# Graph network, one core: selected tiles prepared one chunk earlier, selection from the second pair on, node table split two units a chunk

### What is the reference?

```python
x = layernorm(x + L0(x, src, dst, etype, norm, ...))          # 6250 x 128
# L1, 100000 edges:
x_src = h[src]; x_dst = h[dst]
e = (x_dst - x_src) @ theta.T + x_src @ phi.T                 # = A[dst] + B[src]
e = relu(bn(e, g0, b0))
e = relu(bn(e @ fc1.T, g1, b1))
agg = segment_sum(e, dst) / max(count(dst), 1)
x = layernorm(x + relu(agg + h))
```

### Which lines change?

The preparation of a pair's selected tiles (load of the source numbers, spread, codes, the first two batches of comparisons) moves into the last chunks of the pair before. Selection starts with the second pair instead of the third. So that the table is whole in time, two units are split in a chunk instead of one, in two PSUM banks (4 and 5) instead of one.

```diff
-    FIRST_PICK = 2
+    FIRST_PICK = 1
...
+        def prepares(g, h, use):
+            return h == 1 and not (isinstance(use, int) and not FIRST_PICK <= use + 1 < ODD)
-        def picked_batches(g, h, use, k):
+        def summed_batches(g, h, use, k):
...
+        def compared_batches(g, h, use, k):
+            if prepares(g, h, use) and k == CPG - 1:
+                return 0, 1
+            if not picking(g, h, use):
+                return ()
+            return {1: (2,), 2: (3, 4), 3: (5,), 4: (6, 7), 5: (8,), 6: (9,)}.get(CPG * h + k, ())
...
-        def unit_of(g, k):
-            return CPG * g + k if isinstance(g, int) and CPG * g + k < NBU else None
+        def units_of(g, k):
+            return range(2 * (CPG * g + k), min(2 * (CPG * g + k) + 2, NBU)) if isinstance(g, int) else ()
         def unit_bank(u):
-            return PS[:, 5, 0:len(real_windows(u)) * D].rearrange("p (w d) -> p w d", d=D)
+            return PS[:, 4 + u % 2, 0:len(real_windows(u)) * D].rearrange("p (w d) -> p w d", d=D)
...   (SyncE, load_windows)
-                    if picking(g, h, use) and h == 0:
-                        load_pick(use)
+                    if prepares(g, h, use):
+                        load_pick(use + 1)
...
-                        if isinstance(g, int) and (g, k) == (2 * FIRST_PICK - 1, 0):
+                        if isinstance(g, int) and (g, k) == (0, 3):
                             store_picks()
...   (TensorE)
-            def pick_rows_of(b):
+            def sum_picks(b, spread):
                 if b == 0:
                     take(pe, pick_copied)
                 take(pe, pick_oh_ready)
+                if spread:
+                    spread_picks()
...
-                        if picking(g, h, use) and h == 0 and k == 0:
-                            spread_picks()
...
                             pe.wait_ge(tab_ready, NBU)
-                        for b in picked_batches(g, h, use, k):
-                            pick_rows_of(b)
+                            spread_picks()
+                        for b in summed_batches(g, h, use, k):
+                            sum_picks(b, b == NBATCH - 1 and prepares(g, h, use))
...   (ScalarE)
             def unit_high_part(u):
-                if u >= 1:
-                    act.wait_ge(tab_ready, u)
+                if u >= 2:
+                    act.wait_ge(tab_ready, u - 1)
...
-                    if picking(g, h, use) and h == 0 and k == 0:
+                    if prepares(g, h, use) and k == CPG - 1 and not (isinstance(use, int) and use < FIRST_PICK):
                         code_picks()
                     take(act, look_done)
...
+                    if prepares(g, h, use) and k == CPG - 1 and isinstance(use, int) and use < FIRST_PICK:
+                        code_picks()
...   (VectorE; units_of in place of unit_of on every engine)
-                        if isinstance(g, int) and (g, k) == (1, 1):
+                        if isinstance(g, int) and (g, k) == (0, 1):
                             split_picks()
-                        for b in picked_batches(g, h, use, k):
-                            pick_hots(b)
...
-                        if u is not None:
+                        for u in units_of(g, k):
                             unit_rest_part(u)
+                        for b in compared_batches(g, h, use, k):
+                            pick_hots(b)
```

More of the change, by code:

```diff
@@ L449, in picks @@
             return picking(g, h, use) and h == 1 and k == CPG - 1
-        def picked_batches(g, h, use, k):
+        def prepares(g, h, use):
+            return h == 1 and not (isinstance(use, int) and not FIRST_PICK <= use + 1 < ODD)
+        def summed_batches(g, h, use, k):
             if not picking(g, h, use):
                 return ()
-            at_c = CPG * h + k
-            return {0: (0,), 1: (1, 2), 2: (3,), 3: (4, 5), 4: (6,), 5: (7, 8), 6: (9,)}.get(at_c, ())
+            return {0: (0,), 1: (1, 2), 2: (3,), 3: (4, 5), 4: (6,), 5: (7, 8), 6: (9,)}.get(CPG * h + k, ())
+        def compared_batches(g, h, use, k):
[4 more added lines that the diff above has]
+            return {1: (2,), 2: (3, 4), 3: (5,), 4: (6, 7), 5: (8,), 6: (9,)}.get(CPG * h + k, ())
         def swept_tiles(g, h, use, k):
@@ L708, in one @@
                             further_windows(sp, reach, further)
-                        u = unit_of(g, k)
-                        if u is not None and u >= 2:
-                            load_unit(u)
-                        if isinstance(g, int) and (g, k) == (2 * FIRST_PICK - 1, 0):
+                        for u in units_of(g, k):
+                            if u >= 2:
+                                load_unit(u)
+                        if isinstance(g, int) and (g, k) == (0, 3):
                             store_picks()
-                by_pairs(sp, NG, one, head=FIRST_PICK)
+                by_pairs(sp, NG, one, head=FIRST_PICK, tail=1)
             sp.wait_ge(widest_c_known, 1)
@@ L1040, in one @@
                             pe.wait_ge(tab_ready, NBU)
-                        for b in picked_batches(g, h, use, k):
-                            pick_rows_of(b)
-                by_pairs(pe, NG, one, head=FIRST_PICK)
+                            spread_picks()
+                        for b in summed_batches(g, h, use, k):
+                            sum_picks(b, b == NBATCH - 1 and prepares(g, h, use))
+                by_pairs(pe, NG, one, head=FIRST_PICK, tail=1)
             pe.wait_ge(widest_c_known, 1)
```

### What did one profiled run look like?

One profiled execution on the slowest core, in us unless ns is written; L12 is line 12 of the kernel. 1 busy time (PEld: TensorE's weight loads), 2 busy tenths in 40 slices (PEclk: granted clock), 3 DMA queues, 4 the chain that ended last, 5 costly groups with the idle time before them and its releaser, 6 DMA issues. The chain is left out here.

```text
span 2613.8 us, 47710 instructions
## 1 busy us (share of the span) xinstructions
PE 2119.0 (81%) x13270; PEld 1646.8 (63%) x13271; DVE 1527.0 (58%) x3250; ACT 692.1 (26%) x1175; POOL 1543.9 (59%) x1693
## 2 busy tenths in 40 slices
PE   4766676767676668588898988989889899999997
PEld 3766676766676667345555555555555444999996
DVE  5433344334433446676666666666666788677776
ACT  3211111111111114421111111111111576344444
POOL 6777777777777772777766766666675000950002
PEclk9989888888888889578898989989899899999998
DMA  4222222222222223644433334333343785244442
GB/s 108 73 65 71 71 63 73 71 63 71 72 64 71 63 59 93 201 150 140 134 121 121 123 133 134 120 120 123 126 141 115 260 306 190 98 147 147 154 146 82
DMA packets 133157, 306.23 MB, mean 117 GB/s; under 512 B 34875, under 2 KB 83812, under 8 KB 115296
## 3 DMA queue, kind: packets, MB, share of 16 engines
q1 hardware_dynamic: 77040, 155.43, 18.2%
q0 software_dynamic: 47936, 98.17, 14.4%
q10 hardware_dynamic: 8112, 51.91, 5.0%
HBM read 241.95 MB, written 63.42 MB: 117 GB/s over the span
## 5 line engine op out<-in xcount | busy, mean ns | idle before, releaser
L770 POOL DMA_INDIRECT G<-in_x,srcT x782 | 746.0, 954 | 246.2 <-issue 180.1
L785 POOL DMA_INDIRECT G<-btab,srcT x716 | 675.5, 943 | 347.5 <-issue 197.6
L869 PE MATMUL PS<-BIG,G 128*128 128x192 f32 x1564 | 355.2, 380 | 268.4 <-PEq L36 268.4
L992 PE MATMUL PS<-BIG,ACC 128*128 128x384 bf16 x2112 | 412.2, 356 | 104.6 <-PEq L36 104.6
L869 PEld LDWEIGHTS PS<-BIG,G 128*128 128x128 f32 x1564 | 297.7, 220 | 300.3 <-issue 299.6
L992 PEld LDWEIGHTS PS<-BIG,ACC 128*128 128x128 bf16 x2112 | 212.5, 104 | 259.9 <-issue 155.8
L1146 ACT ACTIVATE BIG<-PS 128x768 f32<-128x768 f32 x196 | 158.5, 809 | 787.0 <-ACTq L36 787.0
L1461 DVE TENSOR_TENSOR ACC<-ACC,PS 128x24 f32 x782 | 140.5, 180 | 330.8 <-DVEq L36 239.9
L880 PE MATMUL PS<-BIG 128*128 128x192 f32 (+1 forms) x1584 | 324.2, 366 | 0.5 <-PEq L36 0.5
L1672 DVE TENSOR_SCALAR BIG<-typ_i 128x1920 bf16<-128x1920 bf16 x220 | 250.3, 1146 | 118.4 <-DVEq L36 117.6
L880 PEld LDWEIGHTS PS<-BIG 128*128 128x128 f32 x1584 | 313.6, 224 | 0.6 <-issue 0.6
(11 more groups left out here) (204 smaller groups left out, 2228.6 us busy)
## 6 DMA issues: line engine op xcount, KB each, us to landing
BIG<-spill SPq DMA_DIRECT2D x90, 1024.0 KB, 4.8
spill<-BIG ACTq DMA_DIRECT2D x49, 1024.0 KB
BIG<-rel_d SPq DMA_DIRECT2D x49, 322.5 KB
G<-in_x,srcT POOLq DMA_INDIRECT x782, 2.5
typ_i<-in_edge_type SPq DMA_DIRECT2D x97, 128.0 KB
BIG<-atab SPq DMA_DIRECT2D x196, 60.0 KB
G<-btab,srcT POOLq DMA_INDIRECT x716
atab<-BIG SPq DMA_DIRECT2D x12, 384.0 KB, 3.0
```

Of the source, the lines that this page charges most:

```text
L770: nc.gpsimd.indirect_dma_start(out=G[0:n, g % 2, t, :], out_offset=None, in_=x, in_offset=bass.IndirectOffsetOnAxis(ap=srcT[0:n, TPG * g + ...
L785: nc.gpsimd.indirect_dma_start(out=G[0:n, g % 2, t, :], out_offset=None, in_=btab[:, :], in_offset=bass.IndirectOffsetOnAxis(ap=srcT[0:n, ...
L869: mm = pe.matmul(PS[:, 2 * c + q // 2, (q % 2) * ZW:(q % 2 + 1) * ZW], G[:, h, TPC * k + q, :], soh[:, p, TPC * c + q, :, :].rearrange("p ...
L992: mm = pe.matmul(picked, table_part(w, a), pick_oh[:, BATCH * (b % 2) + w % BATCH, :], start=(w == 0 and a == 0), stop=False, skip_group_c ...
```

### What were the times without the change?

| | us |
|---|---|
| median of 3 runs (lowest, highest) | 2615.2 (2614.46, 2618.65) |
| the profiled execution's own time | 2615.57 |
| its span in the trace | 2613.8 |
| granted TensorE clock, mean | 0.899 |
| busy: TensorE matmul | 2119.0 (81%) |
| busy: TensorE weight load | 1646.8 (63%) |
| busy: GpSimd | 1543.9 (59%) |
| busy: VectorE | 1527.0 (58%) |
| busy: ScalarE | 692.1 (26%) |

### What did the forecast say?

TensorE bounds the steady pass before the change, GpSimd's gathers after it. The terms -90 - 20 + 10 + 7 sum to -93 us, giving 2522 us, range 2506 to 2556.

### What happened to the run time?

Faster: a run takes 3.6% less time than it did.

The changed kernel takes 2522.97 us (median of 4 runs, 2521.07 to 2523.75) where the kernel before takes 2615.36 (4 runs): a ratio of 0.9643, 95% interval 0.9627 to 0.966, or 92.4 us less. The profiled execution has a span of 2521.7 us.

A forecast was written before the change was run, and what follows sets the result against it.

The forecast's parts named there:

- TensorE's 33.7 us a pair: Steady pair on TensorE: 40.97 us less the 4.90 hole and 2.36 of slow batch; near 35 if a hole stays.
- GpSimd the bound at 36.2: Steady part after the change: GpSimd's 29 gathers a pair, about 1.248 us each, become the bound at 36.2 us.
- The slow batch as the price of the hole: Batch after TensorE's hole in each pair's first chunk: 4.96 us in place of 2.60, as if at half the clock.
- The last gather: End of the gathers: 713 of 1.248 us from 1038.0 put the last near 1928 in place of 2017, -90 us.
- GpSimd standing blocked once: Second pair: 147 sums (about 24 us) behind a two-unit head make TensorE fall behind and block GpSimd, estimated +10 us.
- The trail of TensorE behind the last gather: End of the pass: TensorE, trailing the last gather by most of a pair, would have caught up, up to 20 us more.
- the allowance of 7 us: A hole of 1 to 2 us a pair may stay, leaving TensorE hardly caught up at the end: +7 us.
- The later passes: Everything behind the pass with the change: the prediction's sum has no term for it.
- The strongest way to the other side: Hole moves to the next chunk's one-hots, pair stays 41 us, second pair's sums and head add 25: 2640 us; slower 0.04.

### Why was the prediction right, and which of its terms were not?

The forecast was 2522 us, 2506 to 2556, and the time is 2522.97. The main cause of the gain is the one it named. In each pair's first chunk TensorE stood idle for 4.90 us, until the source numbers were spread, coded and compared, and then ran its first 15 sums in 4.96 us in place of 2.60. Prepared one chunk earlier, the hole is 0.75 us and the batch 2.60 us, and the pair shrinks from 40.96 to 35.26 us. With that early preparation alone, selection starting at the third pair and the table split as before, the kernel took 2509.13 us, 107 us less than the 2616.14 of the kernel before beside it. With the other half alone (selection from the second pair and two table units a chunk, called the head part below) it took 2643.13, 27 us more. So the early preparation is all of the gain, and with the head part beside it the time is 13.8 us longer: 9.4 us of that in the pass, the rest behind it.

**TensorE's 33.7 us a pair, and GpSimd the bound at 36.2.** TensorE's figure was too low, and the prediction then corrected it itself to about 35, for the comparisons that push the next chunk's one-hots back. Measured are 35.26 us: a hole of 0.75 us before the first batch and one of 0.43 us before the second chunk make 1.2 of the 1.6 us. The bound was named rightly. Behind the first 100 us of the pass no gather is blocked, and the last one starts when 712 steps of 1.248 us and 12.9 us of blocking are over. With a third of TensorE's sums left out the time fell by 7.5 us only, to 2515.49, not by the 184 us that 8 us in each of 23 pairs would be worth.

**The slow batch as the price of the hole.** The prediction took 2.36 us a pair for it, as if at half the clock. With the hole in the kernel before filled by 29 useless matmuls a pair, so that the batch began no earlier, the batch took 2.60 us, the granted clock of the steady part rose from 0.91 to 1.00, and the kernel took 2565.87 us, 50.3 us less; 22 pairs of 2.36 us are 52. The Trainium skill, "TensorE: Matmul & The Clock Gate", section "What's actually happening", has the array at one of two clocks, 1.2 or 2.4 GHz, according to how busy it has been. The trace agrees: start to start, the 15 matmuls of 384 columns stand 317 ns apart behind the hole (4.76 us to the next instruction) and 162 ns apart otherwise. The same page, section "Wait — 56ns, not 53.3ns?", gives the distance as the columns over 1.2 GHz at the lower clock and over 2.4 GHz plus about 2.5 ns at the higher; an estimate from it is 320 and 162.5 ns for 384 columns. The trace agrees within 1%.

**The terms of the sum.** The last gather was put 90 us earlier, less 10 us for GpSimd standing blocked once at the denser start of the pass: -80 us. Measured: -78.3 (2017.0 to 1938.7), with 12.9 us of blocking. The trail of TensorE behind the last gather was put 20 us shorter, less 7 us in case it had hardly caught up: -13 us. Measured: from 26.5 us to 7.1, so -19.4; the allowance of 7 us was not needed, as TensorE, 0.9 us a pair faster than the gathers, caught up just at the end of the pass. Together that is 97.7 us less at the end of the pass.

**The later passes** were taken as unchanged, and that step failed: in the trace they are 5.6 us longer, 575.9 in place of 570.4 us. Nearly all of that loss stands at the start of the last pass. There, 180 us behind the end of the pass with the change, two stretches of 10 us in the kernel before and then in the changed one (columns: stretch, length, busy us and instructions of PE, PEld, DVE, ACT, POOL, then granted clock, DMA share, GB/s):

```profile
2223.45:2233.45 10.00, 7.41 (x48) 7.23 (x49) 3.67 (x9) 0.06 (x1) 8.47 (x15) 0.76 0.02 5
2233.45:2243.45 10.00, 10.00 (x92) 10.00 (x91) 8.38 (x18) 5.80 (x8) 9.75 (x18) 1.00 0.01 2
```

```profile
2125.77:2135.77 10.00, 5.72 (x28) 5.16 (x27) 3.50 (x8) 0.00 (x0) 7.88 (x14) 0.67 0.02 5
2135.77:2145.77 10.00, 9.45 (x61) 9.45 (x61) 4.23 (x11) 2.93 (x4) 9.75 (x18) 0.69 0.01 2
```

The same code runs 51 matmuls fewer in those 20 us. TensorE's timeline there tells more, of the kernel before:

```profile
2224.67 4.66 PE L1076 MATMUL PS<-fc1sT,G 128*128 128x128 f32 x24 [1.52 <-DVEq L1780]
2230.69 1.15 PE L1076 MATMUL PS<-fc1sT,G 128*128 128x128 f32 x8 [1.36 <-issue]
```

and of the changed one, with a stretch of its clock (columns as above):

```profile
2127.58 4.94 PE L1088 MATMUL PS<-fc1sT,G 128*128 128x128 f32 x24 [1.52 <-DVEq L1792]
2133.42 0.48 PE L1088 MATMUL PS<-fc1sT,G 128*128 128x128 f32 x2 [0.90 <-issue]
2136.32 1.44 PE L1088 MATMUL PS<-fc1sT,G 128*128 128x128 f32 x6 [2.42 <-issue]
...
2142.34 1.10 PE L1088 MATMUL PS<-fc1sT,G 128*128 128x128 f32 x8
```

```profile
2136.00:2142.00 6.00, 5.68 (x28) 5.68 (x27) 1.67 (x4) 1.92 (x3) 5.75 (x10) 0.50 0.01 3
```

In both, the first 24 matmuls run mostly at the lower clock (0.55 and 0.50 in the first 4 us), and TensorE then stops although the profile shows nothing that it waits for. In the kernel before this stop is one of 1.36 us, and all that follows runs at full clock. In the changed kernel there are two, of 0.90 and of 2.42 us, the second in the middle of a chunk whose matmuls have no wait between them. Behind it the granted clock is 0.50 again, until 2142 us. When it is back, TensorE is 5.1 us behind the kernel before: 2.0 us by the longer stops, the rest by the clock. The kernel before and the four kernels of the experiments (the early preparation alone, the head alone, the hole filled, a third of the sums left out) have one such stop, of 0.93 to 1.38 us, a clock of 1.00 in the second stretch of 10 us, and 570.3 to 570.7 us from the end of the pass to the end of the span. Why the changed kernel stops a second time was not tried and stays open. So the allowance that was too large (7 us) and the loss that was not foreseen (5.6 us) cancel by luck, and the forecast is closer than its terms.

**The strongest way to the other side**, the hole moving to the one-hots' wait while the head adds 25 us, to 2640 us, did not come: the holes that are left are 0.75 and 0.43 us. But its second half was real. The head part alone, without the early preparation, took 2643.13 us. It makes TensorE sum one more pair at its own pace, while the three gathers that it spares are worth nothing as long as GpSimd waits in every pair, and 3.7 us once the gathers are the bound, less than the 12.9 us for which they are then blocked.

### What carries over to other kernels?

A wait that comes back in every turn of a loop can cost more than its own length, as the clock falls with it: here 4.9 us idle cost 7.3. Look for what the wait's chain depends on, and start it in the turn before. When two engines are nearly level (here 35.3 us a pair on TensorE, 36.2 on GpSimd), moving work from one to the other has to be priced again after each change: selecting tiles in one pair more spared GpSimd 3.7 us and, with two table units split a chunk, blocked it for 12.9. So the change is better with that half left out: 2509.13 in place of 2522.97 us.

### What did the runs show of the hardware that was not expected?

Useless matmuls in an idle hole made the kernel 50.3 us faster, at 22 x 29 of them: keeping TensorE busy through a 4.9 us wait held the clock at 1.00 where it had been 0.91.

TensorE stopped where the program has no wait. At the start of the last pass the changed kernel's trace has a stop of 2.42 us between two matmuls of one chunk, the granted clock behind it is 0.50 for 6 us, and the two together account for nearly all of the 5.6 us that are lost there. The five other kernels have only one stop, of 0.93 to 1.38 us, at that place, and their later passes are the shorter ones, 570.3 to 570.7 us. What TensorE did up to there is alike: idle 4.70 and then 1.52 us between short pieces of work, then 24 matmuls. The traces do not show what sets the changed kernel apart. Its four timed runs fit the loss being there in all of them: their spans are 2519.2 to 2521.7 us, where one without the loss would be near 2516.

The gathers kept their 1.248 us beside a TensorE that was hardly ever idle. With the early preparation alone it was 892.6 us for 715 steps; from 1500 to 1800 us the DMA engines were busy for 0.45 of the time there, and the granted clock was 0.99.
